# A relative-attention decoder block: three batches' row turns and value projections move from the front into the first three groups, and two reads move ahead in the DMA queue

## The chip, the cores and the metric

One core of one Trainium2 chip. The metric is the device time of one execution in microseconds (us), lower is better; a kernel's figure is the median of its runs.

## The reference

The input x has 4 batches of 512 rows of 128 features. What matters here is the first third of the block, self-attention with relative positions, 16 heads of 8 dimensions:

```
xn = (x - mu) * rsqrt(var + EPS) * gamma + beta
q = (xn @ Wq + bq)   k = (xn @ Wk + bk)   val = (xn @ Wv + bv)      # 16 heads of 8
p = pe @ Wpos
AC = einsum('bihd,bjhd->bhij', q + u, k)
BD = relative_shift(einsum('bihd,jhd->bhij', q + v, p))
attn = softmax((AC + BD) / sqrt(128))
out = einsum('bhij,bjhd->bihd', attn, val) @ Wf + bf
x = layernorm(x + out)
```

The relative shift moves row i of a 512 x 512 table by an amount that depends on i. After it come a cross attention with 77 context rows, and eight experts of which two are chosen per row. The change doesn't touch these.

## The kernel before

Self-attention runs in 16 groups (`it`, ITS = 16): 4 batches times 4 groups of 4 heads. A group has 16 units (UNITS), 4 heads times 4 tiles of 128 query rows; a unit has the number `n` or, in the loops, `s`, and `k` is its place in the group. So there are 256 units and 64 heads. Each engine has its program written out in order, and semaphores tie them together.

In a unit, TensorE makes the content scores (`content`, L624, into bank psA[n % 2]); VectorE adds the shifted position scores and negates (`negate`, L471); VectorE (even units) or GpSimd (odd units) subtracts the row maximum (`shift`, L477 and L305); TensorE turns the result three units later (`turn`, L632); ScalarE takes the exponential (`exp`, L377); TensorE multiplies with the values, four units at once (`weigh`, L648).

The position scores come by way of HBM, since the shift is done by addresses. TensorE makes them for two heads and one row tile at a time (`positions(n)`, L610, here called pairs; four pairs for two heads). ScalarE, or VectorE for odd pairs below 14, copies a pair into `staged` (`row_pair`, L370 and L461). `staged` holds four heads. SP writes a head of it to HBM (`write(h)`: 1 MB by L244, 64 KB by L246) and reads a head back shifted (`read(h)`, L268) into one of five buffers `bd`. All these go through SP's one queue. Its order before is write 0, 1, 2, 3, read 0, 1, write 4, 5, read 2, 3, write 6, 7, read 4, 5, constants of the cross attention, write 8, 9, read 6, 7, and so on. The first pair that reuses the space of two heads waits for their writes:

```
act.wait_ge(w_land[2 * hp], 32 * it)
act.wait_ge(w_land[2 * hp + 1], 32 * it)
```

Thus pairs 12 and 13 wait for the writes of heads 2 and 3, pair 16 for heads 4 and 5, pair 20 for 6 and 7, pair 24 for 8 and 9, pair 28 for 10 and 11. Pairs 0 to 13 are made in the front, ahead of the loop; pair 14 + s / 2 is made in unit s, ahead of `content(s)`.

The front also normalises x, turns it (`turn_rows(q)`, L662: four 128 x 128 transposes a batch; `rows_T(q)`, L390, copies the result into `xnT`) and makes the values of all four batches (`values(q)`, L668, four matmuls; `biased_values(q)` in the new kernel, an inline loop at L563 before, adds the bias). On TensorE the turns of batches 1 to 3 and the values of all four stand between pair 11 and pair 12. A group's projections (`project`, L592) are in units 0 and 6 and use bank psG with `high` on ScalarE (L361) and `stack` on VectorE (L450).

Of the kernel before, what the change touches and what calls it, by code (L numbers as in the profile page):

```python
# [13 lines left out]
P = 128  # L14
# [4 lines left out]
HG = 4  # L19
# [70 lines left out]
def self_attention(nc, t, ident, epsc, attn, psum, xr, c, c_loaded):  # L90
    with ExitStack() as ctx:
# [51 lines left out]
        ks = sb("ks", [P, 2, S], F32R)  # L143
        ksz = sb("ksz", [P, 2, 4, S], F32R)
        bd = sb("bd", [P, RING, QB, S])
        xh = bd[:, 4, :, :].rearrange("p r (a d) -> p (r a) d", d=D)
        posh = bd[:, 3, :, :].bitcast(F32R)
        wposc = bd[:, 2, 0, :].rearrange("p (g r) -> p g r", g=HG)
        peT = bd[:, 2, 1, :]
# [48 lines left out]
            return a if kind == FOR_K else a.rearrange("e (p t) -> e p t", t=QB)  # L198

        POS_BANK = 0, 0, 1, 0  # L200
        X_BANK = 1, 1, 0, 1
        V_BANK = psA[0], psA[1], psG, psO
        FIRST_STACKS = (0, FOR_BD, 0, psG), (1, FOR_K, 0, psA[1]), (0, FOR_Q, 0, psG), (2, FOR_BD, 1, psO), (2, FOR_Q, 1, psO)

        def stack_no(it, kind):
# [26 lines left out]
        with nc.Block() as block:  # L232
            @block.sync
            def _(sp):
                def write(h):
                    last = h // 2 * QB + QB - 1
                    if last < EARLY:
                        sp.wait_ge(s_row, last // 2 + 1)
                        sp.wait_ge(s_row_early, last // 2 + 1)
                    else:  # L240
                        sp.wait_ge(s_row, last + 1 - EARLY // 2)
                        if last - QB < EARLY:
                            sp.wait_ge(s_row_early, EARLY // 2)
                    sp.dma_start(rows(h), staged[:, h % 4, :, :].rearrange("p r j -> p (r j)")  # L244
                                 ).then_inc(w_land[h % 4], 16)
                    sp.dma_start(next_rows(h), staged[0::P // RUNS, h % 4, 0, :]).then_inc(w_land[h % 4], 16)  # L246

                def load_x(q):
                    sp.dma_start(x[:, 4 * q:4 * q + 4, :],
                                 t["x"][q].rearrange("(p t) d -> p t d", t=QB)).then_inc(x_in[q], 16)  # L250

                load_x(0)
                sp.dma_start(ident[:], t["ident"]).then_inc(id_in, 16)
                sp.dma_start(wst[:], t["wst"]).then_inc(w_in, 16)
                load_x(2)
                for dst, src in ((wv[:], t["wv"]), (bvb[:], t["bv"].to_broadcast([P, P]))):
                    sp.dma_start(dst, src).then_inc(v_in, 16)
                def read(h):
                    sp.wait_ge(w_land[h % 4], 32 * (h // 4 + 1))
                    if h == 2:  # L260
                        sp.wait_ge(pp, HG)
                    if h == 3:
                        sp.wait_ge(pl, HG)
                    if h == 4:
                        sp.wait_ge(xe, B)
                    if h >= RING:
                        sp.wait_ge(s_neg, QB * (h - RING + 1))
                    sp.dma_start(bd[:, h % RING, :, :].rearrange("p r j -> p (r j)"),  # L268
                                 shifted(h)).then_inc(r_land[h % RING], 16)

                sp.wait_ge(padz, 1)
                for h in range(HEADS + 2):
                    if h < HEADS:
                        write(h)
                    if h >= 3 and h % 2:
                        read(h - 3)
                        read(h - 2)
                    if h == 7:
                        for dst, src in ((c["wf"][:], t["wf"]), (c["bf"][:], t["bf"].to_broadcast([P, D])),
                                         (c["bo"][:], t["bo"].to_broadcast([P, D])), (c["negc"][:], t["negc"]),  # L280
                                         (c["wq2"][:], t["wq2"].rearrange("g e r -> e g r")),
                                         (c["wk2"][:], t["wk2"].rearrange("g e r -> e g r")),
                                         (c["wv2"][:], t["wv2"]), (c["wo2"][:], t["wo2"]),
                                         (c["ctx"][:], t["ctx"].rearrange("b m d -> m b d"))):
                            sp.dma_start(dst, src).then_inc(c_loaded, 16)

            @block.gpsimd
            def _(pool):
# [39 lines left out]
                pool.wait_ge(kz_zero, 1)  # L328
                pool.wait_ge(zeroed, 5)
                pool.wait_ge(rs, 2)  # L330
                for i in range(QB, NT):
                    pool.tensor_scalar(xh[:, i, :], x[:, i, :], mv[:, i, 0:1], rstd[:, i:i + 1],
                                       ALU.subtract, ALU.mult).then_inc(xhp, 1)
                pool.wait_ge(xhp, NT - QB)
                for h in range(4):
                    key_band(0, h)
                values(0)
                for n in range(N):
                    if n % 2:
                        shift(n)  # L340
# [11 lines left out]
            def _(act):  # L352
# [35 lines left out]
                def rows_T(q):  # L388
                    act.wait_ge(tp, q + 1)
                    act.activation(xnT[:, q * S:(q + 1) * S].rearrange("e (p t) -> e t p", t=QB),  # L390
                                   psA[X_BANK[q]].rearrange("e (t p) -> e t p", t=QB), ACT.Identity,
                                   bias=gb[:, 1:2], scale=gb[:, 0:1]).then_inc(xe, 1)

                def root(n, tiles):
# [30 lines left out]
                row_pair(8)  # L425
                pos_high(3)
                row_pair(10)
                for q in range(1, B):
                    rows_T(q)
                row_pair(12)  # L430
                for s in range(N + LAG):
                    it, k = s // UNITS, s % UNITS
# [6 lines left out]
                        high(stack_no(it, FOR_K), projection_no(it, FOR_K), FOR_K, (it + 1) % HG)  # L439
                    if s >= LAG:  # L440
                        exp(s - LAG)

            @block.vector
            def _(v):
# [72 lines left out]
                def inverse(n, tiles):  # L517
                    v.wait_ge(sq, n)
                    v.reciprocal(rstd[:, tiles], rstd[:, tiles]).then_inc(rs, 1)

                def early_row_pair(n):
                    row_pair(n, psum[:, 2:4, :])

# [21 lines left out]
                first_stack(0)  # L545
                inverse(2, slice(QB, NT))
                early_row_pair(1)
                early_row_pair(3)
                first_stack(1)
                early_row_pair(5)  # L550
# [6 lines left out]
                early_row_pair(9)  # L557
                pos_low(3)
                early_row_pair(11)
                v.wait_ge(v_in, 32)  # L560
                for q in range(B):
                    v.wait_ge(vp, q + 1)
                    v.tensor_tensor(v_all[:, 4 * q:4 * q + 4, :],  # L563
                                    V_BANK[q].rearrange("p (t d) -> p t d", t=4),
                                    bvb[:].rearrange("p (a d) -> p a d", a=1).to_broadcast([P, 4, D]),
                                    ALU.add).then_inc(ve, 1)
                early_row_pair(13)
                for s in range(N + 4 + LAG + 6):
                    it, k = s // UNITS, s % UNITS
# [10 lines left out]
                        stack(stack_no(it, kind), kind, it + 2)  # L580
                    if it + 1 < ITS and k == 8:
                        stack(stack_no(it, FOR_K), FOR_K, it + 1)

            @block.tensor
            def _(pe):
                def project(kind, it, bank=psG, used=None):
                    b, g = it // HG, it % HG
                    if used is not None:
                        pe.wait_ge(s_stk, used)
                        pe.wait_ge(ve, 3)  # L590
                    half = slice(P, 2 * P) if kind == FOR_K else slice(0, P)
                    pe.matmul(bank, wst[:, g, half], xnT[:, S * b:S * b + S], start=True,  # L592
                              stop=True).then_inc(s_proj, 1)
# [20 lines left out]
                def content(n):  # L614
# [3 lines left out]
                    if r == 0:  # L618
                        pe.wait_ge(s_kz, 4 * it + h + 1)
                    if n < 2:  # L620
                        pe.wait_ge(ve, n + 1)
                    if n >= 2:
                        pe.wait_ge(s_neg, n - 1)
                    pe.matmul(psA[n % 2], qus[:, it % 3, r * P:(r + 1) * P], ksz[:, it % 2, h, :], start=True,  # L624
# [11 lines left out]
                def weigh(blk):  # L636
                    it, k, h, r = place(QB * blk)
                    pe.wait_ge(s_exp, QB * blk + QB)
                    if blk == 0:
                        pe.wait_ge(ve, B)  # L640
                    if blk >= 2:
                        pe.wait_ge(s_norm, blk // 2)
                    if k == 0:
# [15 lines left out]

                def turn_rows(q):  # L660
                    for k in range(QB):
                        last = pe.transpose(psA[X_BANK[q]][:, k * P:(k + 1) * P], xh[:, QB * q + k, :], ident[:])  # L662
                    last.then_inc(tp, 1)

                def values(q):
# [14 lines left out]
                pe.wait_ge(w_in, 16)  # L680
                pe.wait_ge(xe, 1)
                project(FOR_Q, 0, psG)
                early_positions(0)
                early_positions(1)
                project(FOR_K, 0, psA[1])
# [2 lines left out]
                project(FOR_Q, 1, psO)  # L688
                for n in range(4, 8):
                    early_positions(n)  # L690
                pe.wait_ge(pl, 1)
                project_pos(1)
                pe.wait_ge(s_stk, 2)
                project_pos(2)
# [3 lines left out]
                project_pos(3)  # L698
                early_positions(10)
                early_positions(11)  # L700
                pe.wait_ge(pl, 3)
                pe.wait_ge(xhp, QB)
                turn_rows(1)
                pe.wait_ge(pl, 4)
                pe.wait_ge(xhp, 2 * QB)
                turn_rows(2)
                pe.wait_ge(xe, 2)
                pe.wait_ge(xhp, 3 * QB)
                turn_rows(3)
                pe.wait_ge(v_in, 32)  # L710
                pe.wait_ge(xe, 3)
                values(0)
                pe.wait_ge(xe, 4)
                values(1)
                pe.wait_ge(s_stk, 3)
                values(2)
                pe.wait_ge(s_stk, 5)
                values(3)
                early_positions(12)
                early_positions(13)  # L720
                for s in range(N + 4 + LAG + 6):
# [8 lines left out]
                        project(FOR_Q, it + 2, used=stack_no(it, FOR_BD))  # L730
                    if it + 1 < ITS and k == 6:
                        project(FOR_K, it + 1, used=stack_no(it, FOR_K))
                    if s >= 9 and s % 4 == 1 and (s - 9) // 4 < HEADS:
                        weigh((s - 9) // 4)
                    if s >= 15 and s % 8 == 7 and (s - 15) // 8 < HEADS // 2:
# [1044 lines left out]
```

## Time and profile before

| what | us |
|---|---|
| three runs | 723.66, 730.73, 731.84 |
| median | 730.73 |
| the profiled execution, its own time | 725.53 |
| its span, first to last instruction | 723.8 |
| mean granted TensorE clock | 0.973 |

The time of the profiled execution is its span and 1.7 us around it. Self-attention takes the first 404 us. Within a view, a row gives a start, a duration, engine, line, operation and tiles; what stands in brackets is the time that the engine was idle just before and what ended it.

### The profile page before, as it was taken

How to read it: one execution, taken by the hardware profiler on the slowest of the kernel's cores; microseconds unless marked ns; L12 is line 12 of the kernel's file. 1: busy time of each engine (PE TensorE's matmuls, PEld its weight loads, DVE VectorE, ACT ScalarE, POOL GpSimd, SP SyncE). 2: the span in 40 equal slices, each digit the busy share in tenths (PEclk: the TensorE clock that was granted, in tenths of full speed). 3: DMA queues.
4: the chain of work that ended last, by engine and by line, in shares of the span. 5: the costliest groups of instructions: out<-in, count | busy, mean ns of one | idle time of the engine just before them, and what ended most of it. 6: DMA issues, size and time to landing. Idle time of an engine off the chain costs nothing. (4 is left out here: it accounts for less than half of the span.)

```text
span 723.8 us, 16269 instructions
## 1 busy us (share of the span) xinstructions
PE 665.4 (92%) x5628; PEld 494.1 (68%) x5628; DVE 551.8 (76%) x1351; ACT 563.5 (78%) x875; POOL 345.8 (48%) x344
## 2 busy tenths in 40 slices
PE   4889999999999999999998788999689999999993
PEld 1356666676666766667677546888668888888882
DVE  5667777778777787777887498886765887787877
ACT  3668778788887888878865578998478999999993
POOL 4537766777667776777778413225000332133300
PEclk9989999999999999999999999999869999999997
DMA  3799999999999999999992200000004122122101
GB/s 127 297 376 356 392 389 401 400 386 403 393 394 383 380 393 384 381 393 372 394 376 106 60 1 1 1 0 1 1 1 149 65 83 87 30 87 87 58 0 59
DMA packets 34433, 156.48 MB, mean 216 GB/s; under 512 B 5995, under 2 KB 12447, under 8 KB 16959
## 3 DMA queue, kind: packets, MB, share of 16 engines
q1 hardware_dynamic: 33503, 154.56, 56.2%
q10 hardware_dynamic: 864, 1.05, 0.5%
q8 instruction: 40, 0.66, 0.4%
q14 instruction: 26, 0.21, 0.1%
HBM read 83.04 MB, written 72.56 MB: 215 GB/s over the span
## 5 line engine op out<-in xcount | busy, mean ns | idle before, releaser
L305 POOL TENSOR_SCALAR neg<-neg,nmax 128x512 f32<-128x512 f32 x128 | 214.2, 1674 | 98.0 <-DVE nmax L471 95.0
L471 DVE CUSTOM_DVE_ANT_0 neg<-psum,bd 128x512 f32<-128x512 f32 x256 | 175.4, 689 | 78.3 <-PE psum L624 76.3
L370 ACT ACTIVATE staged<-psum 128x1024 f32<-128x1024 f32 x121 | 124.3, 1027 | 54.6 <-PE psum L610 48.4
L377 ACT ACTIVATE probT<-psum 128x512 f32<-128x512 f32 x256 | 149.8, 597 | 17.2 <-PE psum L632 15.2
L632 PE MATMUL psum<-ident,neg 128*128 128x128 f32 x1024 | 155.3, 274 | 2.5 <-POOL neg L305 2.1
L632 PEld LDWEIGHTS psum<-ident,neg 128*128 128x128 f32 x1024 | 126.6, 141 | 30.6 <-issue 8.0
L624 PE MATMUL psum<-ksz,qus 128*128 128x512 f32 x256 | 135.5, 529 | 0.0
L1525 DVE TENSOR_TENSOR hl<-hf,hh 128x512 fp32r<-128x512 f32 x128 | 93.8, 738 | 37.9 <-ACT hh L1474 35.3
L1470 ACT ACTIVATE hf<-psum,b 128x512 f32<-128x512 f32 x128 | 88.2, 689 | 12.5 <-PE psum L1621 5.5
L1474 ACT ACTIVATE hh<-psum,b 128x512 fp32r<-128x512 f32 x128 | 87.3, 682 | 0.0
L610 PE MATMUL psum<-pos,qvs 32*128 32x512 f32 x256 | 64.6, 509 | 17.3 <-issue 10.6
L624 PEld LDWEIGHTS psum<-ksz,qus 128*128 128x128 f32 x256 | 48.6, 190 | 37.2 <-issue 33.9
L648 PE MATMUL psum<-probT,vz 128*32 128x128 f32 x2048 | 69.2, 276 | 0.7 <-ACT probT L377 0.7
L477 DVE TENSOR_SCALAR neg<-neg,nmax 128x512 f32<-128x512 f32 x128 | 65.5, 512 | 0.0
L1369 POOL COPY b2e<-b 128x1 f32 (+1 forms) x8 | 3.9, 482 | 117.5 <-DVE part L1548 70.2
L648 PEld LDWEIGHTS psum<-probT,vz 128*32 128x32 f32 x2048 | 52.0, 109 | 11.5 <-issue 10.4
L610 PEld LDWEIGHTS psum<-pos,qvs 32*128 32x128 f32 x256 | 24.6, 189 | 47.2 <-issue 35.2
L361 ACT ACTIVATE hi<-psum,biasm,lom 128x512 fp32r<-128x512 f32 x48 | 37.3, 777 | 19.8 <-DVE qvs L450 12.2
L1621 PE MATMUL psum<-x2Th,w1h 128*128 128x512 f32 x126 | 50.3, 399 | 2.0 <-ACT hh L1474 1.6
L1640 PE MATMUL psum<-hh,w2h 128*128 128x512 f32 x128 | 50.8, 397 | 0.0
L1640 PE MATMUL psum<-hl,w2h 128*128 128x512 f32 x128 | 50.1, 392 | 0.0
L1640 PE MATMUL psum<-hh,w2l 128*128 128x512 f32 x128 | 50.1, 391 | 0.0
(169 smaller groups left out, 1080.5 us busy)
## 6 DMA issues: line engine op xcount, KB each, us to landing
bd_rows<-staged SPq DMA_DIRECT2D x64, 1026.0 KB, 6.8
bd<-bd_rows SPq DMA_DIRECT2D x64, 1024.0 KB, 10.0
share<-gate_rows SPq DMA_DIRECT2D x8, 1024.0 KB, 4.7
bd_rows<-staged SPq DMA_DIRECT2D x64, 64.1 KB, 7.6
w<-in_w SPq DMA_DIRECT2D x16, 256.0 KB, 3.0
out<-final SPq DMA_DIRECT2D x4, 256.0 KB, 2.2
wst<-in_wst SPq DMA_DIRECT2D x1, 520.0 KB, 6.8
xr<-in_x SPq DMA_DIRECT2D x2, 256.0 KB, 5.4
```

Source lines behind the costliest of these rows:

```text
L305: pool.tensor_scalar(neg[:, n % NEGS, :], neg[:, n % NEGS, :], nmax[:, n % NEGS:n % NEGS + 1], None, ALU.subtract).then_inc(s_sub, 1)
L370: act.activation(staged[:, 2 * hp:2 * hp + 2, r, 1:ROW], psD, ACT.Copy).then_inc(s_row, 1)
L377: act.activation(probT[:, blk % 2, n % 4, :, :], psT[n % 2].rearrange("p (j i) -> p j i", j=QB), ACT.Exp, scale=-1.0).then_inc(s_exp, 1)
L471: v.tensor_tensor_reduce(neg[:, n % NEGS, :], psA[n % 2], bd[:, h % RING, n % QB, :], -SCALE, HUGE, ALU.add, ALU.min, nmax[:, n % NEGS:n % ...
L610: last = pe.matmul(bank[:, a, :], qvs[band, it % 2, r * P:(r + 1) * P], pos[band, it % HG, :], start=True, stop=True)
L624: pe.matmul(psA[n % 2], qus[:, it % 3, r * P:(r + 1) * P], ksz[:, it % 2, h, :], start=True, stop=True).then_inc(s_ac, 1)
L632: last = pe.transpose(psT[n % 2][:, j * P:(j + 1) * P], neg[:, n % NEGS, j * P:(j + 1) * P], ident[:])
L648: last = pe.matmul(psO[BAND * r:BAND * r + BAND, 0:P], vz[:, it % 2, j, h, :], probT[:, blk % 2, r, j, :], start=j == 0 and h % 2 == 0, st ...
L1470: act.activation(hf[:, c, :], psum[:, c, :], ACT.Gelu_apprx_tanh, bias=w.b1[:, par, c:c + 1]).then_inc(s["gelu"], 1)
L1474: act.activation(hh[:, k % 2, c, :], psum[:, c, :], ACT.Gelu_apprx_tanh, bias=w.b1[:, par, c:c + 1]).then_inc(s["gelu_high"], 1)
L1525: v.tensor_tensor(hl[:, k % 2, c, :], hf[:, c, :], hh[:, k % 2, c, :].bitcast(F32), ALU.subtract).then_inc(s["gelu_low"], 1)
L1640: last = pe.matmul(psum[:, bankY + k % YS, :], parts[0][a][:, par, c, :], parts[1][x][:, k % 2, c, :], start=c == 0 and (a, x) == PASSES[0 ...
```

## The change

- The turns and values of batch q = 1, 2, 3 leave the front. In group q - 1, TensorE turns the batch's rows in unit 10 (into bank psG), ScalarE copies them in unit 11, TensorE makes the values in unit 12 (psG), VectorE adds the bias in unit 13.
- The values of batch 0 are made behind the first Q projection, ahead of pair 0, into psA[0].
- The normalised rows live in `attn` and not in a `bd` buffer, so `read(4)` loses a wait. GpSimd makes those of batch 3 behind the first key bands and values.
- Waits that protected banks are replaced to suit.
- SP's order becomes write 0, write 1, read 0, write 2, read 1, write 3, write 4, write 5, read 2, read 3, and from there as before.

```diff
-        xh = bd[:, 4, :, :].rearrange("p r (a d) -> p (r a) d", d=D)
+        xh = attn
...
-        X_BANK = 1, 1, 0, 1
-        V_BANK = psA[0], psA[1], psG, psO
+        X_BANK = psA[1], psG, psG, psG
+        V_BANK = psA[0], psG, psG, psG
...
-                    if h == 4:
-                        sp.wait_ge(xe, B)
...
-                    if h >= 3 and h % 2:
+                    if h in (1, 2):
+                        read(h - 1)
+                    if h >= 5 and h % 2:
                         read(h - 3)
                         read(h - 2)
...
-                for i in range(QB, NT):
-                    pool.tensor_scalar(xh[:, i, :], x[:, i, :], mv[:, i, 0:1], rstd[:, i:i + 1],
-                                       ALU.subtract, ALU.mult).then_inc(xhp, 1)
-                pool.wait_ge(xhp, NT - QB)
+                row_hats(range(QB, 3 * QB))
                 for h in range(4):
                     key_band(0, h)
                 values(0)
+                pool.wait_ge(s_vz, 2)
+                row_hats(range(3 * QB, NT))
...
-                for q in range(1, B):
-                    rows_T(q)
...
                     if s >= LAG:
                         exp(s - LAG)
+                    if it + 1 < B and k == 11:
+                        rows_T(it + 1)
...
                 early_row_pair(1)
+                biased_values(0)
                 early_row_pair(3)
...
+                    if it + 1 < B and k == 13:
+                        biased_values(it + 1)
...
-                        pe.wait_ge(ve, 3)
+                        pe.wait_ge(ve, min(it - (1 if kind == FOR_K else 2), B - 1) + 1)
...
                     if n < 2:
-                        pe.wait_ge(ve, n + 1)
+                        pe.wait_ge(pl, HG)
...
                     if blk == 0:
-                        pe.wait_ge(ve, B)
+                        pe.wait_ge(s_stk, 5)
...
                 project(FOR_Q, 0, psG)
+                pe.wait_ge(v_in, 32)
+                pe.wait_ge(pl, 1)
+                values(0)
                 early_positions(0)
...
                 early_positions(11)
-                turn_rows(1), turn_rows(2), turn_rows(3) and values(0) to values(3), with their waits
                 early_positions(12)
...
+                    if it + 1 < B and k == 10:
+                        pe.wait_ge(s_stk, stack_no(it, FOR_K) + 1)
+                        pe.wait_ge(xhp, QB * (it + 1))
+                        turn_rows(it + 1)
+                    if it + 1 < B and k == 12:
+                        pe.wait_ge(xe, it + 2)
+                        values(it + 1)
```

## Rows read from the trace of the kernel before

**Rows 1.** The page's second part: 40 slices of the span, busy tenths.

```profile
PE   4889999999999999999998788999689999999993
DMA  3799999999999999999992200000004122122101
```

**Rows 2.** Windows: stretch, length, busy of each engine, clock, DMA share, GB/s.

```profile
20.00:40.00 20.00, 16.71 (x70) 8.78 (x72) 13.73 (x16) 12.41 (x15) 7.86 (x13) 1.00 0.88 334
46.80:53.60 6.80, 6.55 (x21) 4.28 (x20) 3.66 (x9) 5.64 (x8) 3.46 (x2) 0.52 0.97 391
100.00:350.00 250.00, 241.86 (x2533) 171.46 (x2533) 195.36 (x542) 203.59 (x299) 180.10 (x155) 1.00 1.00 391
```

**Rows 3.** Timeline of VectorE: the first negation of groups 3 and 4.

```profile
112.72 0.69 DVE L471 CUSTOM_DVE_ANT_0 neg<-psum,bd 128x512 f32<-128x512 f32 x1
135.36 0.69 DVE L471 CUSTOM_DVE_ANT_0 neg<-psum,bd 128x512 f32<-128x512 f32 x1
```

**Rows 4.** Timeline of the front, 11 to 42 us: start, us, engine, line.

```profile
11.51 1.92 PE L592 MATMUL psum<-xnT,wst 128*128 128x512 f32 x2
...
15.57 1.22 PE L610 MATMUL psum<-pos,qvs 32*128 32x512 f32 x4 [2.14 <-DVE qvs L450]
...
32.62 1.02 ACT L370 ACTIVATE staged<-psum 128x1024 f32<-128x1024 f32 x1
...
33.52 3.33 ACT L390 ACTIVATE xnT<-psum,gb 128x512 f32<-128x512 f32 x3
...
34.84 0.66 PE L662 MATMUL psum<-ident,bd 128*128 128x128 f32 x4 [0.69 <-ACT xnT L390]
...
35.97 3.88 PE L668 MATMUL psum<-wv,xnT 128*128 128x128 f32 x32 [0.47 <-ACT xnT L390]
...
40.32 1.03 ACT L370 ACTIVATE staged<-psum 128x1024 f32<-128x1024 f32 x1 [3.46 <-PE psum L610]
...
41.40 0.50 PE L610 MATMUL psum<-pos,qvs 32*128 32x512 f32 x2 [0.88 <-ACT staged L370]
```

**Rows 5.** Timeline of SP's queue: issues of writes 3, 7, 11 and reads 0, 1.

```profile
29.29 0.85 SPq L246 DMA_DIRECT2D bd_rows<-staged  x1
...
30.18 2.62 SPq L268 DMA_DIRECT2D bd<-bd_rows  x2
...
46.84 0.59 SPq L246 DMA_DIRECT2D bd_rows<-staged  x1
...
72.19 0.60 SPq L246 DMA_DIRECT2D bd_rows<-staged  x1
```

**Rows 6.** DMA view: issue to landing (last number, us) of those issues, in order.

```profile
bd_rows<-staged SPq DMA_DIRECT2D x1, 64.1 KB, 5.3
...
bd<-bd_rows SPq DMA_DIRECT2D x2, 1024.0 KB, 8.2
...
bd_rows<-staged SPq DMA_DIRECT2D x1, 64.1 KB, 13.3
...
bd_rows<-staged SPq DMA_DIRECT2D x1, 64.1 KB, 13.4
```

**Rows 7.** Timeline, 74 to 87 us: pairs 24 and 28, and who waited behind.

```profile
74.19 1.03 ACT L370 ACTIVATE staged<-psum 128x1024 f32<-128x1024 f32 x1 [1.76 <-DMA bd_rows<-staged]
...
75.27 0.50 PE L610 MATMUL psum<-pos,qvs 32*128 32x512 f32 x2 [1.05 <-ACT staged L370]
...
85.74 1.03 ACT L370 ACTIVATE staged<-psum 128x1024 f32<-128x1024 f32 x1 [1.88 <-DMA bd_rows<-staged]
...
86.81 0.50 PE L610 MATMUL psum<-pos,qvs 32*128 32x512 f32 x2 [0.62 <-ACT staged L370]
```

**Rows 8.** Timeline of group 6, units 11 to 13, around the new places.

```profile
196.60 1.21 ACT L377 ACTIVATE probT<-psum 128x512 f32<-128x512 f32 x2
...
197.86 0.60 PE L632 MATMUL psum<-ident,neg 128*128 128x128 f32 x4
...
198.21 0.49 PE L624 MATMUL psum<-ksz,qus 128*128 128x512 f32 x1
```

More of the change, by code:

```diff
@@ L330, in _, with row_hats @@
                 pool.wait_ge(rs, 2)
-                for i in range(QB, NT):
-                    pool.tensor_scalar(xh[:, i, :], x[:, i, :], mv[:, i, 0:1], rstd[:, i:i + 1],
-                                       ALU.subtract, ALU.mult).then_inc(xhp, 1)
-                pool.wait_ge(xhp, NT - QB)
+                def row_hats(tiles):
+                    for i in tiles:
+                        pool.tensor_scalar(xh[:, i, :], x[:, i, :], mv[:, i, 0:1], rstd[:, i:i + 1],
+                                           ALU.subtract, ALU.mult).then_inc(xhp, 1)
+                    pool.wait_ge(xhp, tiles.stop - QB)
+                row_hats(range(QB, 3 * QB))
                 for h in range(4):
@@ L390, in rows_T @@
                     act.activation(xnT[:, q * S:(q + 1) * S].rearrange("e (p t) -> e t p", t=QB),
-                                   psA[X_BANK[q]].rearrange("e (t p) -> e t p", t=QB), ACT.Identity,
+                                   X_BANK[q].rearrange("e (t p) -> e t p", t=QB), ACT.Identity,
                                    bias=gb[:, 1:2], scale=gb[:, 0:1]).then_inc(xe, 1)
@@ L519, in inverse, with biased_values @@
                     v.reciprocal(rstd[:, tiles], rstd[:, tiles]).then_inc(rs, 1)
+                def biased_values(q):
+                    if q == 0:
+                        v.wait_ge(v_in, 32)
+                    v.wait_ge(vp, q + 1)
+                    v.tensor_tensor(v_all[:, 4 * q:4 * q + 4, :],
+                                    V_BANK[q].rearrange("p (t d) -> p t d", t=4),
+                                    bvb[:].rearrange("p (a d) -> p a d", a=1).to_broadcast([P, 4, D]),
+                                    ALU.add).then_inc(ve, 1)
                 def early_row_pair(n):
@@ L559, in _ @@
                 early_row_pair(11)
[L560 to L566, printed above, removed]
                 early_row_pair(13)
@@ L661, in turn_rows @@
                     for k in range(QB):
-                        last = pe.transpose(psA[X_BANK[q]][:, k * P:(k + 1) * P], xh[:, QB * q + k, :], ident[:])
+                        last = pe.transpose(X_BANK[q][:, k * P:(k + 1) * P], xh[:, QB * q + k, :], ident[:])
                     last.then_inc(tp, 1)
@@ L690, in _ @@
                     early_positions(n)
-                pe.wait_ge(pl, 1)
+                pe.wait_ge(ve, 1)
                 project_pos(1)
@@ L700, in _ @@
                 early_positions(11)
[L701 to L718, printed above, removed]
                 early_positions(12)
```

## The prediction

> **What bounds the kernel now.** I read the page's slices first. Self-attention is the first 22 slices, and there both TensorE and the DMA engines are at nine tenths almost throughout [rows 1]. So two resources could set the pace, and the question is which one does where. The windows say the same in numbers: from 100 to 350 us TensorE is busy 241.86 of 250 us and the DMA share is 1.00 at 391 GB/s [rows 2].
>
> The timeline decides it. From group 3 on, a group takes 22.64 us (135.36 less 112.72, [rows 3]), and the following groups repeat this to a few hundredths. A queue that was behind would make that jitter, so from there TensorE's written order is the bound: in units 11 to 13 it goes from one operation to the next without idle time [rows 8], while the transfers land just in time. A group moves 4 heads, each 1026.0 + 64.1 KB out and 1024.0 KB in [rows 6], which is 8.66 MB (KB of 1024 bytes); at 391 GB/s [rows 2] that is 22.1 us. The margin of the DMA is therefore 0.5 us a group, and nothing that is late in the queue is caught up quickly.
>
> Up to group 1 the queue is the bound. Pairs 24 and 28, which wait for the writes of heads 8, 9 and 10, 11, are held up by a DMA for 1.76 and 1.88 us on ScalarE, and TensorE behind them for 1.05 and 0.62 us [rows 7]. Write 11's second part was issued at 72.19 and landed 13.4 us later, at 85.6 [rows 5, 6]; pair 28 began at 85.74 [rows 7]. Write 7's second part landed at 46.84 + 13.3 = 60.1 [rows 5, 6].
>
> **The front: what is removed.** Between pair 11 and pair 12 TensorE has three batches of turns and four of values. Pair 10's copy ends at 33.64 and pair 12's copy begins at 40.32, after 3.46 us in which ScalarE waited for TensorE; content follows behind pair 14 at 41.40 [rows 4]. Were nothing else in the way, pair 12 could be copied 5.8 us earlier, at about 34.5. That is the gain which one would expect.
>
> I don't expect it, because of the same change's reads. Pair 12 reuses the space of heads 2 and 3 and waits for their writes. Before, write 3 landed at 29.29 + 5.3 = 34.6 [rows 5, 6], just in time for 34.5. Now reads 0 and 1 stand ahead of it in SP's one queue. Before, the same four writes and two reads were through when read 1 landed. The two reads were issued from 30.18 on, some 1.4 us apart, with a median of 8.2 us [rows 5, 6]: on average at 39.1, and the second 1.5 us later, 40.6, since 1.05 MB take 3.0 us at about 350 GB/s, where the front's window has 334 GB/s with its first idle stretch in it [rows 2]. Write 3 now comes last of the same six, so it lands at 39.5 to 40.6. Pair 12 starts then instead of at 40.32. Pair 13, on VectorE, waits for the same. Behind pair 12's copy TensorE waits with pair 14 and all of content. **The front's gain is 0 (-0.8 to +0.3 us).** TensorE's 6.9 us (34.5 to 41.4) become idle time.
>
> The Trainium skill speaks to this order ("DMA: Bandwidth & Descriptors", "Queues, rings and completion order"): on each DMA engine descriptors are consumed in ring order, though completion isn't strictly first in, first out. The trace agrees as far as its landings go, 34.6 for write 3 and 40.6 for read 1, in the order of issue. If the queue did not keep order, the write could land near 36 and the rival of the real front gain below would hold.
>
> **Values of batch 0, earlier.** TensorE finishes the first projection at 13.43 and idles 2.14 us until 15.57 [rows 4]. Eight records go in there. At the later clock 32 take 3.88 us, 0.97 for eight; this stretch runs at the lower of the two clock levels (the projection took 0.96 us a record, the later rows 0.5), so about 1.94 us, 13.5 to 15.45. It just fits: 0 to +0.3 us. This cover is thin, and if it is late, everything is, since the first write starts later. Its bias add (0.69 us a batch) goes into an idle stretch of VectorE behind pair 1. GpSimd's rows of batch 3 (four of 0.79 us) come behind work that is needed in the front, and it then waits for unit 1 anyway: 0.
>
> **Units 10 to 13 of groups 0, 1, 2: what is added.** They are called free, but TensorE has no idle time there; the other engines have. By group 6's rows [rows 8]:
> - Turns in unit 10: four transposes, 0.66 us as a group [rows 4]; the row of a like turn overlaps the next matmul and costs 0.35 from start to start (198.21 less 197.86). I take 0.6, between, nearer the turn's own row.
> - Unit 12 waits for the copy of unit 11. ScalarE's exponential of unit 8 ends at 197.81; the turns move it to 198.4; the copy takes 1.11 (three in 3.33, [rows 4]): 199.5. TensorE would be ready for the values at 198.21 + 0.6 = 198.8. It waits 0.7 (0 to 1.2). Queued behind are content 13, the turn and `weigh`.
> - Values: 0.97, all on TensorE's path.
> - The copy on ScalarE delays the next pair's copy by 1.1, but its TensorE reader comes over 2 us later: 0. The bias add of 0.69 falls on VectorE, idle for over 0.6 us there: 0.
>
> The sum is 2.3 us a group (0.35 + 0.97 = 1.3 to 2.9), three times 6.9.
>
> **What the queue hides.** Pairs 24 and 28 can't begin before 74 and 85.6, and TensorE waited 1.05 + 0.62 = 1.7 us there [rows 7]. Lateness up to that is free. Group 2 has no such wait, so its 2.3 us stand. 6.9 - 1.7 = **+5.2 us**; with the low ends 3.9 - 1.7 = +2.2, with the high ones 8.7 - 1.7 = +7.0.
>
> **Clock.** The granted clock was at the lower level (0.5) from 46.8 to 53.6, after a stretch in which TensorE was busy only in part, and TensorE was busy 6.55 of these 6.8 us [rows 2]. Now TensorE idles 6.9 us ahead of the loop, so the low stretch comes earlier, about 40 to 47, where units 0 to 3 have less TensorE work (no `weigh` yet). That can save 1 us or so; if it also stays low as before, it costs up to half of 6.8, 3.4. I take 0.
>
> Everything behind self-attention follows its end one for one. Against the profiled execution: 725.5 + 5.2 = 730.7. The median of the runs is 730.7, and the four executions of before average 727.9; from that comes 733.1. I forecast **733**. About 1% (7.3 us) is what a measurement can tell from no change here.
>
> **Rivals.**
> 1. The front's gain is real: write 3 lands by 36, or the transfers of the first 85 us go faster once they are asked for earlier. Then up to 5.8 us are gained in the front against 6.9 us less what is hidden. For it: 350 GB/s in that stretch against 391 later. Against it: the share of 1.0, and write 11's landing at 85.6, which depends on bytes since 22 us and not on when TensorE starts. It decides if write 3 lands before 38. With 1.3 us a group (3.9) against 5.8 it gives -2, with the queue's waits hiding 1.7 of it -3.6: 722 to 724 against the profile, 724 to 726 against the average.
> 2. The added work costs nothing, because TensorE's units have slack that the modelled matmul ends hide: 728, no change. Against it: the constant 22.64.
> 3. The clock: TensorE's long wait adds a low stretch and doesn't replace one: 5.2 + 3.4 = +8.6, 736.5. The page "TensorE: Matmul & The Clock Gate" of the Trainium skill ("What's actually happening") says that the throttled state is the default and activity releases it. The trace has one such spell after a partly idle stretch, which fits.
> 4. The reads do not move at all (their landing waits hold them to the old times): front gain 0 as well, so the time is that of the forecast.
>
> **Chances.** Forecast (+2.2 to +7.0) 0.55, the fourth rival with it; rival 2 (-1 to +2.2) 0.15; rival 1 (-1 and below) 0.15; rival 3 (over +7) 0.15. Faster by over 1% needs rival 1 at its best together with a low median: 0.08. Slower by over 1% is rival 3 and a part of the forecast's upper end: 0.2. Within: 0.72. The range goes from rival 1's upper half, 725, to rival 3 with a little for the median, 740.
>
> **What would show it.** Right: write 3's landing at 39.5 to 40.6 and pair 12's copy on ScalarE released by a DMA; TensorE idle from 34 to 41; the first content at 41 to 42; groups 0 to 2 longer in units 10 to 13 by 2.3 us, with an idle of about 0.7 ahead of L668; pairs 24 and 28 with shorter DMA waits; group 3 still 22.6. Wrong: content near 35, or units 12 and 13 as long as before. What would overthrow it most easily is the queue's order, since it carries the front.

## The result

| kernel | median us | lowest to highest | runs |
|---|---|---|---|
| before | 729.60 | 723.66 to 731.84 | 12 |
| changed | 734.80 | 732.46 to 736.90 | 12 |

The changed kernel takes 1.008 (95% interval 1.006 to 1.010) of the time before, 5.2 us more. A second measurement, further down, gave 1.0065 (1.0041 to 1.0089). The profiled execution took 734.21 us, its span 732.4. Ratios leave out a kernel's runs that are over 1.5% above its fastest; only the last kernel below has such runs, two of its twelve.

**The front.** The timeline of SP's queue and of ScalarE, VectorE and TensorE in the changed kernel, around pair 12; the last fence line of the DMA view is write 3's second part, issue to landing:

```profile
26.38 0.57 SPq L266 DMA_DIRECT2D bd<-bd_rows  x1
27.18 0.77 SPq L244 DMA_DIRECT2D bd_rows<-staged  x1
...
29.93 0.55 SPq L266 DMA_DIRECT2D bd<-bd_rows  x1
30.58 0.72 SPq L244 DMA_DIRECT2D bd_rows<-staged  x1
31.34 0.72 SPq L246 DMA_DIRECT2D bd_rows<-staged  x1
...
42.03 1.03 ACT L375 ACTIVATE staged<-psum 128x1024 f32<-128x1024 f32 x1 [6.32 <-DMA bd_rows<-staged]
42.05 1.22 DVE L466 COPY staged<-psum 128x1024 f32<-128x1024 f32 x1 [5.54 <-DMA bd_rows<-staged]
43.11 0.79 PE L620 MATMUL psum<-pos,qvs 32*128 32x512 f32 x2 [5.76 <-ACT staged L375]
```

```profile
bd_rows<-staged SPq DMA_DIRECT2D x1, 64.1 KB, 10.6
```

31.34 + 10.6 = 41.94, and pair 12's copy starts at 42.03 after 6.32 us in which ScalarE waited for a DMA. Before it had waited for TensorE and started at 40.32 [rows 4]. Where TensorE had its front work, it now has an idle stretch of 5.76 us.

The two reads ahead of write 3 delay it twice. Their own bytes go first, and SP stands still besides: `read(h)` begins with a wait until write h has landed, and while SP waits it can't issue write 3 either. The list of SP's waits from 21 to 32 us has this line, which the kernel before doesn't have, and the window from 27 to 33 us moves fewer bytes than before (first line changed, second before; the last number is GB/s):

```profile
SPq L266 <- DMA bd_rows<-staged: 2.4, 2, 1.3
```

```profile
27.00:33.00 6.00, 4.72 (x9) 1.33 (x7) 4.37 (x6) 2.96 (x4) 2.02 (x3) 1.00 0.97 286
27.00:33.00 6.00, 4.72 (x16) 1.62 (x15) 4.31 (x6) 3.93 (x6) 0.64 (x2) 1.00 1.02 415
```

Write 3's second part was issued at 31.34 instead of 29.29 [rows 5], though the first write of this execution came only 0.5 us later (21.80 against 21.31). No run separates the two parts of the delay.

**The units.** The first negations of groups 1, 2, 3 and 4 (VectorE's timeline), for comparison with [rows 3]:

```profile
69.80 0.69 DVE L476 CUSTOM_DVE_ANT_0 neg<-psum,bd 128x512 f32<-128x512 f32 x1
94.62 0.69 DVE L476 CUSTOM_DVE_ANT_0 neg<-psum,bd 128x512 f32<-128x512 f32 x1
119.40 0.69 DVE L476 CUSTOM_DVE_ANT_0 neg<-psum,bd 128x512 f32<-128x512 f32 x1
142.13 0.69 DVE L476 CUSTOM_DVE_ANT_0 neg<-psum,bd 128x512 f32<-128x512 f32 x1
```

Groups 1 and 2 take 24.8 us each, group 3, without new work, 22.7. Group 3 begins 6.7 us later than before (119.40 against 112.72). What the new work does inside group 2 stands in the timeline of units 10 to 13; [rows 8] are the same places in a group without it:

```profile
110.34 0.60 PE L672 MATMUL psum<-ident,attn 128*128 128x128 f32 x4
110.69 0.48 PE L634 MATMUL psum<-ksz,qus 128*128 128x512 f32 x1
...
111.64 0.60 ACT L382 ACTIVATE probT<-psum 128x512 f32<-128x512 f32 x1 [0.45 <-PE psum L642]
112.14 1.27 ACT L395 ACTIVATE xnT<-psum,gb 128x512 f32<-128x512 f32 x1
112.30 0.60 PE L642 MATMUL psum<-ident,neg 128*128 128x128 f32 x4
113.20 1.06 ACT L375 ACTIVATE staged<-psum 128x1024 f32<-128x1024 f32 x1
113.46 1.16 PE L678 MATMUL psum<-wv,xnT 128*128 128x128 f32 x8 [0.56 <-ACT xnT L395]
114.37 0.48 PE L634 MATMUL psum<-ksz,qus 128*128 128x512 f32 x1
```

Behind the turn at 112.30 the next matmul would start 0.35 us later, at 112.65, going by the same place without new work (198.21 less 197.86). The values start at 113.46, 0.81 late, since the copy on ScalarE ends only then. They hold TensorE until 114.37, 0.91. The four transposes add 0.43 (units 10 and 11 together 2.40 us against 1.97 in group 3). The sum is 2.15 us.

### The profile page after: what moved, and what is told of

Same layout as the page of the kernel before. It is cut to its first block and busy times, and to the rows that moved or that the text cites. A ratio compares the mean times of both kernels' runs of the same rounds, so it can differ in the third digit from the quotient of the medians.

```text
span 732.4 us, 16269 instructions
## 1 busy us (share of the span) xinstructions
PE 669.6 (91%) x5628; PEld 496.2 (68%) x5628; DVE 551.6 (75%) x1351; ACT 564.9 (77%) x875; POOL 346.7 (47%) x344
## 5 line engine op out<-in xcount | busy, mean ns | idle before, releaser
L620 PE MATMUL psum<-pos,qvs 32*128 32x512 f32 x256 | 66.6, 524 | 19.2 <-issue 10.6
```

The lines of the kernel that those rows point to most:

```text
L620: last = pe.matmul(bank[:, a, :], qvs[band, it % 2, r * P:(r + 1) * P], pos[band, it % HG, :], start=True, stop=True)
```

## The experiments

Kernels that ran together share the runs of the kernel before; kernels that ran at different times are compared by their ratios to it. Line numbers differ a little from kernel to kernel.

**The old order of reads in the changed kernel.**

```diff
-                    if h in (1, 2):
-                        read(h - 1)
-                    if h >= 5 and h % 2:
+                    if h >= 3 and h % 2:
```

> The changed kernel with the old order of the queue: reads 0 and 1 behind write 3 again. Queue theory (mine): write 3 lands at about 35 instead of 41.9, pair 12's copy begins at 36 to 37 and is no longer released by a DMA, the first negation waits for read 0 at about 38 to 39. But pairs 16, 20, 24, 28 wait for the same bytes as before, so the front's 5 us are mostly lost again at pairs 16 to 28; the first negation of group 3 (119.40 in the changed kernel) comes at 116.5 to 118.5 and the run is 1 to 3 us below the changed kernel: 732 to 734 where before is 729.6, still slower than before. Rival (the front is paid one for one): group 3 begins 5 to 6 us earlier, 729 or below.

Measured: 729.68 us, 1.0012 (0.9992 to 1.0033) of before. The changed kernel stands at 1.008 and 1.0065, so the place of the two reads alone costs it 0.5 to 0.7%, 4 to 5 us. ScalarE's timeline has pair 12's copy at 33.31, 8.7 us earlier than in the changed kernel's profile. It is still released by write 3's landing, which the expectation had ruled out. The loss that my theory expected is there in one place only, pair 16 at 46.08, which waits for write 5:

```profile
33.31 1.03 ACT L373 ACTIVATE staged<-psum 128x1024 f32<-128x1024 f32 x1 [1.21 <-DMA bd_rows<-staged]
...
46.08 1.03 ACT L373 ACTIVATE staged<-psum 128x1024 f32<-128x1024 f32 x1 [2.05 <-DMA bd_rows<-staged]
```

VectorE's first negations of groups 0 and 3:

```profile
36.12 0.69 DVE L474 CUSTOM_DVE_ANT_0 neg<-psum,bd 128x512 f32<-128x512 f32 x1 [1.11 <-DMA bd<-bd_rows]
...
114.43 0.69 DVE L474 CUSTOM_DVE_ANT_0 neg<-psum,bd 128x512 f32<-128x512 f32 x1
```

The first comes 8.5 us earlier than in the changed kernel (44.66), of which 2.4 are an earlier first write in this execution (19.44 against 21.80); the second comes 5.0 earlier. Group 0 gives back 3.6, groups 1 and 2 nothing. The changed kernel's second profile, further down, compares better, since its first write comes at the same time (19.47): there pair 12 is 7.0 us later than here, the first negation 6.8, and group 3 still 6.0. The expectation of 116.5 to 118.5 for group 3, and of 732 to 734, missed: behind pair 16 no pair waits for the queue.

**The new order of reads alone, in the kernel before.** The same edit the other way round.

> The kernel before with nothing but the new order of the two reads. Queue theory: write 3 lands at about 41 here too; TensorE's turns and values fill the time until 39.8 anyway, so pair 12's copy begins at 41 to 42 instead of 40.3 and the units shift by 0.5 to 1.5 us, of which the queue-bound stretch up to pair 28 takes some back: 0 to +1 us against before, no difference that can be measured well. Rival (early reads help, since head 0 lands 4 us earlier): 1 us or more faster than before.

Measured: 727.21 us, 0.9983 (0.9956 to 1.0010). No difference that can be told. With turns and values in the front, TensorE isn't ready for pair 12 before 40.9 anyway. Write 3, issued last at 29.34, lands at 40.5, 0.4 us ahead of that, and doesn't hold it up. The margin is thin, but in the medians the reads hurt only together with the emptied front.

**The changed kernel without the work of batches 1 to 3.** `turn_rows`, `rows_T`, `values` and `biased_values` of q = 1, 2, 3 are left out; every projection and value is batch 0's.

```diff
-                    if it + 1 < B and k == 11:
-                        rows_T(it + 1)
-                    if it + 1 < B and k == 13:
-                        biased_values(it + 1)
-                    if it + 1 < B and k == 10:  ... turn_rows(it + 1)
-                    if it + 1 < B and k == 12:  ... values(it + 1)
```

> The changed kernel, leaving out the turns, copies, values and bias adds of batches 1 to 3; the projections and values use batch 0 throughout, so this part of the computation is changed. It prices the work put into units 10 to 13. My theory: pair of units 12 and 13 goes back from 4.7 to 2.98 us and pair 10 from 2.40 to 1.96 in group 2, 2.2 us; in groups 0 and 1 the queue's waits at pairs 24 and 28 come back (1.0 and 0.6), so of 6.5 us 1.5 to 2.5 are lost: 4 to 5 us below the changed kernel, that is about as before (729 to 731). Rival (the units' work was hidden, and the loss is all in the front): within 1 us of the changed kernel.

Measured: 728.45 us, 0.9996 (0.9970 to 1.0022). Against the changed kernel's 1.008 that is 0.8%, 6.1 us, and more than the 4 to 5 that I expected; against the second measurement, 1.0065, it is 5.0. Three times 2.15 is 6.5. It tells two things. The units' work is paid in full, or nearly so. And the new front without it is no faster than the old front, as far as these intervals tell. In its profile pair 12's copy still waits for the queue:

```profile
39.20 1.03 ACT L375 ACTIVATE staged<-psum 128x1024 f32<-128x1024 f32 x1 [7.78 <-DMA bd_rows<-staged]
```

The first negations of groups 0, 1 and 2 show something else, which comes up again below: groups 1 and 2 take 22.67 and 22.65 us, but group 0 takes 25.94, though no work was added to it. The two profiles of the kernel before have 23.2 and 23.3 there.

```profile
41.83 0.69 DVE L474 CUSTOM_DVE_ANT_0 neg<-psum,bd 128x512 f32<-128x512 f32 x1 [1.39 <-PE psum L630]
67.77 0.69 DVE L474 CUSTOM_DVE_ANT_0 neg<-psum,bd 128x512 f32<-128x512 f32 x1
90.44 0.69 DVE L474 CUSTOM_DVE_ANT_0 neg<-psum,bd 128x512 f32<-128x512 f32 x1
```

**Values two units later in the changed kernel.**

```diff
-                    if it + 1 < B and k == 13:      # biased_values
+                    if it + 1 < B and k == 15:
...
-                    if it + 1 < B and k == 12:      # values
+                    if it + 1 < B and k == 14:
```

> The changed kernel with the values in unit 14 and their bias in unit 15, two units further behind the copy that they wait for. My theory: TensorE's idle of about 0.6 us ahead of the values goes, and nothing else: groups 0 to 2 shorter by 0.6 us each, 1.2 to 1.8 us below the changed kernel, unless the queue's waits take 0.5 of it. Rival (the cost is the matmuls' own, the wait runs beside other work): same as the changed kernel.

Measured: 732.12 us, 1.0053 (1.0028 to 1.0079) against 1.008 and 1.0065 for the changed kernel, 1 to 2 us less. The intervals overlap, so the times leave the gain open. The profiles show it: groups 1 and 2 take 24.14 us each instead of the 24.8 that both profiles of the changed kernel have.

```profile
93.54 0.69 DVE L476 CUSTOM_DVE_ANT_0 neg<-psum,bd 128x512 f32<-128x512 f32 x1
...
117.68 0.69 DVE L476 CUSTOM_DVE_ANT_0 neg<-psum,bd 128x512 f32<-128x512 f32 x1
```

So moving the values takes 0.6 us of a group's 2.15 away, most of the wait for the copy. About 1.5 are left, near the 1.34 of TensorE's own work in the units above.

**The kernel before, profiled again.** No edit.

> The kernel before, unchanged, profiled once more: do TensorE's waits of 1.05 and 0.62 us at pairs 24 and 28 belong to the kernel or to that one execution? My theory of a queue that binds up to pair 28 expects them again within 0.5 us, and group 3's first negation at 112 to 113. The rival, to which the old-reads and reads-alone runs point (neither shows these waits), expects group 1 near 22.7 us and not 24.4.

Measured: 728.49 us in one run. Its list of waits for ScalarE from 42 to 120 us:

```profile
ACT staged L370 <- PE psum L610: 13.2, 13, 4.3
ACT hi L361 <- DVE qvs L450: 3.5, 4, 1.4
ACT hi L361 <- PE psum L592: 2.2, 7, 0.9
ACT probT L377 <- PE psum L632: 0.5, 1, 0.5
```

No DMA stands among them. Pairs 24 and 28 didn't wait for the queue, and group 1 took 22.66 us where the first profile had 24.36. The waits of [rows 7] belonged to that one execution.

**Constants later, in the kernel before.**

```diff
-                    if h == 7:
+                    if h == 23:
```

> The kernel before with the nine loads of constants (1.1 MB, 2.8 us of the queue) issued behind head 23's write and not behind head 7's. If the queue binds up to pair 28, write 9 lands 2 to 3 us earlier, the waits at pairs 24 and 28 are gone and the run is 1 to 1.7 us faster than before. If those waits were of one execution alone, no difference: within 0.5 us.

Measured: 729.49 us, 0.9998 (0.9975 to 1.0022). With 1.1 MB less in the queue's first 85 us no difference can be told. By itself this doesn't refute the theory, since the interval reaches down to 1.8 us faster, and 1 to 1.7 were expected. The profiles weigh more: no pair waits for a DMA in this one, nor in the second one of before, where the constants are still early.

**Batch 1 back in the front, old reads, later values.** In this and the next ones the loop's new work is kept for the later batches alone.

```diff
                 early_positions(11)
+                pe.wait_ge(pl, 3)
+                pe.wait_ge(xhp, QB)
+                turn_rows(1)
                 early_positions(12)
                 early_positions(13)
+                pe.wait_ge(s_stk, 3)
+                pe.wait_ge(xe, 2)
+                values(1)
```

> The changed kernel with the old order of reads, batch 1's turns and values back in the front (turned ahead of pair 12, values behind pair 13), and the values of batches 2 and 3 in unit 14, their bias in unit 15. In the old-reads run group 0 took 28.7 us against 25.1 since pair 16 waits for write 5 at 46.1, so work ahead of that is free: group 0's 2.2 us go. The later values save 0.6 us in each of groups 1 and 2. Expected 3 to 3.5 us below the old-reads run, 726 to 727, and 2 to 3 us below before. Rival (pair 16 is late by as much as the front is): only the 1.2 us, 728.5.

Measured: 727.86 us, 0.9991 (0.9966 to 1.0017). By the ratios it is 1.5 us below the old-reads run. Its group 3 begins at 112.87 (114.43 there). That lies between the theory's 3 to 3.5 and the rival's 1.2, and can't be told from before.

**And the constants later.** The kernel just above, with `if h == 23`.

> The run before this one (batch 1 in the front) and the constants issued behind head 23's write. If the queue still binds past pair 16 anywhere, 1 to 2 us below it; if not, the same within 0.5 us.

Measured: 726.15 us, 0.9969 (0.9945 to 0.9994), the first kernel here that is faster than before by more than its interval. The 1.7 us below its neighbour are too little for their intervals to tell the two apart.

**The changed kernel again.** No edit.

> The changed kernel once more, on the chip of the three runs beside it. Group 0 to 2 as in its first profile (24.8 us each in groups 1 and 2); pair 12 released by write 3's landing. Its first write came at 21.8 us where the other profiles have 18.7 to 21.4: if the start of the front is of one execution alone, it is near 20 here and the first negation near 43 instead of 44.7. Median 4 to 6 us above before.

Measured: 733.43 us, 1.0065 (1.0041 to 1.0089). Pair 12's copy and the first negations of groups 0, 1 and 3:

```profile
40.28 1.03 ACT L375 ACTIVATE staged<-psum 128x1024 f32<-128x1024 f32 x1 [8.13 <-DMA bd_rows<-staged]
```

```profile
42.91 0.69 DVE L476 CUSTOM_DVE_ANT_0 neg<-psum,bd 128x512 f32<-128x512 f32 x1 [1.39 <-PE psum L634]
70.78 0.69 DVE L476 CUSTOM_DVE_ANT_0 neg<-psum,bd 128x512 f32<-128x512 f32 x1
120.42 0.69 DVE L476 CUSTOM_DVE_ANT_0 neg<-psum,bd 128x512 f32<-128x512 f32 x1
```

The first write came at 19.47 us, as expected near 20. The front is therefore 1.75 us shorter than in the first profile, and yet group 0 is 2.7 us longer, 27.9 against 25.1. The windows of this run (stretch, length, busy of each engine, clock, DMA share, GB/s) show a low clock in it:

```profile
40.00:46.00 6.00, 4.64 (x9) 2.08 (x10) 2.88 (x6) 3.06 (x4) 0.09 (x1) 0.50 1.05 365
46.00:52.00 6.00, 4.09 (x18) 2.75 (x17) 5.43 (x13) 4.47 (x6) 3.70 (x3) 0.78 0.99 416
52.00:58.00 6.00, 6.00 (x19) 3.42 (x17) 1.80 (x5) 3.74 (x6) 1.86 (x2) 0.53 1.02 360
58.00:64.00 6.00, 6.00 (x66) 4.62 (x65) 4.32 (x12) 4.67 (x8) 4.54 (x6) 1.00 1.09 357
```

TensorE, after 7.6 us without work, runs at the lower level, rises, and falls back once more until about 58. In the first profile it was at the lower level's pace too right behind its idle stretch (a projection matmul took 0.95 us at 44.42), but from 50.48 on content matmuls took 0.50, full speed, without a second spell, and units 4 to 7 took 6.5 us against 9.2 here. The run without the units' work has the second course: its clock is 0.50 from 40 to 52 us, and units 4 to 7 take 8.8.

**The best version again, with a neighbour.** No edit to the kernel with batch 1 in the front and later constants.

> The kernel with batch 1 in the front, old reads, later values and later constants, once more, to make sure of its 0.9969 (0.9945 to 0.9994) against before and for comparison with the next. 1.5 to 3 us below before.

Measured: 727.11 us, 0.9979 (0.9956 to 1.0001). The interval just takes in no change. With the first measurement it is some 2 us, a quarter of a per cent, below before.

**Batch 2 in the front too.** Turned into psA[0] behind batch 1; values into psO.

```diff
+                pe.wait_ge(pl, 4)
+                pe.wait_ge(xhp, 2 * QB)
+                turn_rows(2)
                 early_positions(12)
...
+                pe.wait_ge(s_stk, 5)
+                pe.wait_ge(xe, 3)
+                values(2)
```

> As the run before it, with batch 2's turns and values in the front too, so that only batch 3's are in units (of group 2). In the profile with batch 1 in front, group 0 still has 4.6 us of waiting at pair 16, for write 5. If that wait hides the front, group 1 goes from 24.4 to 22.65, the first unit of head 2 comes no later, and the run is 1.3 to 1.8 us below e7. Rival (the front's work is paid in full, since the pairs that write 5 needs come later as well): the same as e7 within 0.5 us.

Measured: 728.00 us, 0.9988 (0.9961 to 1.0015), 0.9 above its neighbour by median, not 1.3 to 1.8 below. Its runs go from 722 to 731, so the median leaves it open to some 1.5 us. In its profile group 1 takes the expected 22.64 us, and group 3 starts at 107.91. But that profile belongs to one of its fastest runs (724.37), whose first write came at 17.88, and doesn't speak for the rest.

**And early matmuls.**

```diff
+                pe.wait_ge(kz_zero, 1)
+                for _ in range(6):
+                    pe.matmul(psT[0], ksz[:, 0, 0, 0:P], ksz[:, 0, 1, :], start=True, stop=True)
                 pe.wait_ge(id_in, 32)
                 pe.wait_ge(xhs, QB)
                 turn_rows(0)
+                for _ in range(3):
+                    pe.matmul(psT[0], ksz[:, 0, 0, 0:P], ksz[:, 0, 1, :], start=True, stop=True)
```

> As the run before it, with nine matmuls on zeros in TensorE's idle time at 4.4 to 7 us and behind batch 0's turns; their result isn't read. They test the clock: in all profiles the front's matmuls of 512 columns take 0.96 us where they later take 0.5. If more work ahead raises the clock earlier, the first write comes at 17 to 19 us and the run is 1 to 2 us below e8. If not, the first write stays near 19 to 20, or is later by up to 0.5 us as the matmuls stand in the way: the same within 0.5 us.

Measured: 727.07 us, 0.9961 (0.9930 to 0.9991), lowest run 720.05, highest 731.79. The ratio flatters it: the two runs that it leaves out are its longest, 731.36 and 731.79, and with all twelve the medians give 0.9975. That isn't told from the kernel above (0.9988). In its profiled run (730.84) the projection at 10.29 takes 0.51 us a matmul, where the first profile of before takes 0.96 at 11.51 and its second 0.83; but from 16.56 on it is 1.04 again, and the first write comes at 21.14, no earlier than in others. Whether the matmuls gain anything on the average isn't settled; the spread between runs, 11.7 us, is wider than that of any other kernel here.

## Why the prediction was right, and which step of it was wrong

The forecast was 733 us from a step of +5.2; the measured step is +5.2 (and +4.6 the second time). That the first agrees to a tenth is luck: one of its terms was wrong, and without it the same sum gives 6.5.

- **The front gains nothing: right in its mechanism, with write 3's landing forecast too early.** Write 3 released pair 12 in all four profiles with the new read order and an emptied front, at 42.03, 42.02, 40.28 and 39.20; the forecast was 39.5 to 40.6. But that was worked out from an execution whose first write came at 21.31. Counted from its own first write (21.80, 21.41, 19.47, 18.74) pair 12 starts 20.2 to 20.8 us later, where the forecast says 18.2 to 19.3. The forecast counted bytes only (write 3 "comes last of the same six") and left out that SP stands still until writes 0 and 1 have landed, 2.4 us in the first profile, and that the queue moves less meanwhile (286 GB/s against 415). That no gain was left in spite of this fits the run without the units' work, 0.9996 of before. The old front was priced from its fastest execution: pair 12 came 19.0 us behind the first write there, but 22.3 in the second profile of before, so the two misjudgements offset each other as far as these profiles show, which is luck again.
- **Values of batch 0 in TensorE's gap: right.** They took 2.04 us there against 1.94 forecast. They began at 14.09 and not at 13.5, since TensorE waited 0.62 us for VectorE's `pos`, a wait that the forecast didn't have. Pair 0 started at 16.06, 0.3 behind the end of its input at 15.74; before, this step took 0.15.
- **Units 10 to 13 cost 2.3 us a group: right,** 2.15 measured. The terms were 0.6, 0.7 and 0.97; they measured 0.43, 0.81 and 0.91.
- **"What the queue hides", 1.7 us: this step failed.** It read the DMA waits of pairs 24 and 28 [rows 7] as a property of the kernel. The second profile of before doesn't have them, nor do those of the changed kernel, with old reads, without the units' work and with later values. Where some of it is left (ScalarE waited 0.71 us at pair 28 with the reads alone, 0.74 and 0.23 at pairs 24 and 28 with batch 1 in the front), group 1 is longer by 0.5 us at most. I had inferred a queue-bound stretch up to pair 28 from one execution's last-moment landings and from the DMA share of 1.0. That share stands in the steady groups as well, where TensorE binds. The old-reads run is the clearest evidence: if the first 85 us were bound by bytes, its 4 to 5 us couldn't have passed through.
- With that term gone the sum is 0 + 3 x 2.15 = 6.5 us. The medians say 5.2 and 4.6, the starts of group 3 in two profiles each say 6.7 and 8.1 (119.40 and 120.42 against 112.72 and 112.28). Part of the difference arises behind self-attention, in code that the change doesn't touch. From the last negation to the first matmul of the experts the two profiles of before take 123.6 and 126.2 us, those of the changed kernel 125.6 and 123.6, with a granted clock from 400 to 450 us of 0.97 and 0.90, 0.94 and 0.97. Such spells differ from execution to execution of one kernel; whether they explain all of the 1 to 2 us stays open, and the intervals of the ratios (1.004 to 1.010, 3 to 7 us) take in 6.5.
- **The rivals.** The real gain of the front was priced with the right condition, write 3 before 38; with the old reads it comes true, and is worth 4 to 5 us. The second, that the added work costs nothing, is wrong: without it the kernel is 5.0 to 6.1 us faster. The clock rival isn't refuted: of the four profiles with the new reads and an emptied front, two (the changed kernel's second and the one without the units' work) have low clock until beyond 52 us, and group 0 is 2.7 us longer in them. The other two have only the earlier low stretch that the forecast took. On the mean of the four that is 1.4 us which the forecast put at 0, and it makes the gap between the sum and the medians wider. The fourth rival, reads that don't move, is wrong: read 0 went out at 26.38 instead of 30.18.

## What to carry to other kernels

A stall's length is what the next-latest thing leaves of it. Before work is taken out from under a wait, list what else the waiting instruction needs, each with its landing time; here the same edit put one of these behind two reads in SP's one queue, and it landed 7 us later. Count the waits of the engine that issues the transfers too, and not only their bytes: while it waits for one landing, it issues nothing else. A unit is free only if the engine that gets the work is idle in it; look at that engine's own row, not at the others'. And before a wait of 1 us in one profile becomes a term of a sum, look for it in a second profile.

## What the runs showed of the hardware that was not expected

- The front's pace differs from run to run of the same kernel by TensorE's clock. In the second profile of before, the stretch from 20 to 40 us has a mean granted clock of 0.53:

```profile
20.00:40.00 20.00, 17.52 (x58) 9.83 (x57) 10.98 (x13) 11.60 (x13) 6.48 (x11) 0.53 0.98 385
```

  There 23 of the values' matmuls took 4.08 us, in the first profile 32 took 3.88 [rows 4]. Yet group 3 began at 112.28 there and at 112.72 in the first: its first write had come 1.9 us earlier, and its group 1 had no waits for the queue.
- The clock column can read 1.00 where the matmuls run at the lower level. In the first profile of before it is 1.00 from 20 to 40 us [rows 2], but four matmuls of 512 columns at 25.14 take 3.78 us, exactly as long as the four at 23.24 in the second profile, where the column reads 0.50. Only from 30.87 on do they take half as long (1.13 us for two). In the changed kernel's first profile the column is 1.00 too where a projection matmul takes 0.95. The durations are the better witness for the front.
- The first write came between 17.9 and 21.8 us in the fourteen profiles of this study, with nearly the same work ahead of it.
- A DMA share of 1.0 over 250 us didn't mean that the queue bound anything: in the same windows groups repeated to 0.04 us, and 1.1 MB less in the queue made no difference that can be told. Nor does the share tell the rate: from 27 to 33 us it is 0.97 in the changed kernel and 1.02 before, at 286 and 415 GB/s.
